# Softmax denominators summed ahead of the weighted values, norm centering moved from the activations into two weights, and a new order of the work

## What was changed

In the second attention the denominators (ones times the exponentials) are summed for both column halves before the weighted values, into two banks of their own, and their reciprocals are taken half by half; so are the division, the output linear, the residual sum, the last linear, the last sum and the stores (four in place of two). The centering of the two layer norms in front of the query weights and of the last weights is taken out of the activations: TensorE computes the column means of those two weights, VectorE subtracts them from the weights (two subtractions of 128x512), and the raw x is turned. Keys are scaled by their norm factor in place, and queries in the same instruction that applies their weights; both are then turned by plain transposes in place of products with a scaled diagonal. The RMS epsilon is a 257th column of the tile whose squares are summed, so GpSimd no longer adds it; constants that were applied there move to the scaling of the keys. Several `keep_busy` are gone, and all five lists stand in another order (also in the first attention, whose reordered lines are cut here).

```diff
@@ -296,21 +300,17 @@
                 P.tensor_tensor(rstd[s][b][:, :], ve[s][b][:, :], minus_half[:, :], ALU.pow)\
                     .then_inc(ln_rstd[s], 1)
-            def rms(ssq, ms, ready, times, made, rrms, done, b):
+            def rms(ssq, ready, rrms, done, b):
+                pool.wait_ge(halves, 1)
                 pool.wait_ge(ready, nth(ready, b, 1))
-                P.tensor_scalar(ms[b][:, :], ssq[b][:, :], times / D, times * EPS_RMS, ALU.mult, ALU.add)\
-                    .then_inc(made, 1)
-                pool.wait_ge(made, nth(made, b, 1))
-                pool.wait_ge(halves, 1)
-                P.tensor_tensor(rrms[b][:, :], ms[b][:, :], minus_half[:, :], ALU.pow).then_inc(done, 1)
+                P.tensor_tensor(rrms[b][:, :], ssq[b][:, :], minus_half[:, :], ALU.pow).then_inc(done, 1)
             def rms_k(b):
-                rms(ssq_k, ms_k, k_ssq, 1.0, k_ms, rrms_k, k_rrms, b)
+                rms(ssq_k, k_ssq, rrms_k, k_rrms, b)
             def rms_q(b):
...
             def exponent():
                 P.memset(minus_half[:, :], -0.5).then_inc(halves, 1)
+                for b in range(B):
+                    for t in (k_tok, q_tok):
+                        P.memset(t[b][:, D:D + 1], (D * EPS_RMS) ** 0.5).then_inc(eps_added, 1)
+            def mean_weights():
+                P.memset(mean_of[:, :], 1.0 / D).then_inc(mean_of_set, 1)
             def zeros():
...
@@ -577,10 +585,16 @@
                 V.tensor_copy(ident_b[:, :], ident).then_inc(consts_made, 1)
                 V.tensor_copy(pick[:, :], consts[:, PICK:PICK + C * PAIR]).then_inc(consts_made, 1)
+            def center_weights(n, w, bank):
+                dve.wait_ge(w_mean[n], 1)
+                V.tensor_tensor(w, w, bank[:, 0:D].unsqueeze(1).to_broadcast([128, C, D]), ALU.subtract)\
+                    .then_inc(w_centered[n], 1)
             def k_bias(b):
                 dve.wait_ge(kv_rows_in, 16)
                 dve.wait_ge(key_out, nth(key_out, b, 1))
-                V.tensor_tensor(k_tok[b][:, :], key_banks[b][:, 0:D], rows[:, K_B, :], ALU.add).then_inc(k_taken, 1)
+                V.tensor_tensor(k_tok[b][:, 0:D], key_banks[b][:, 0:D], rows[:, K_B, :], ALU.add).then_inc(k_taken, 1)
             def v_bias(b):
@@ -592,9 +606,10 @@
                                 rows[:, V_B, :].rearrange("n (u r d) -> n u r d", r=PAIR, d=HD), ALU.add)\
                     .then_inc(v_taken, 1)
-            def diagonal(rrms, diag, ready, done, b):
-                dve.wait_ge(ready, nth(ready, b, 1))
-                V.tensor_scalar(diag[b][:, :], ident, rrms[b][:, :], None, ALU.mult).then_inc(done, 1)
+            def scale_keys(b):
+                dve.wait_ge(k_rrms, nth(k_rrms, b, 1))
+                V.tensor_scalar(k_tok[b][:, 0:D], k_tok[b][:, 0:D], rrms_k[b][:, :], D * HD ** -0.5, ALU.mult, ALU.mult)\
+                    .then_inc(k_scaled, 1)
             def max_first(b, j, g):
                 dve.wait_ge(scored0, nth(scored0, b, GROUPS * j + g + 1))
@@ -689,7 +704,7 @@
                 dve.wait_ge(q_out, nth(q_out, b, 1))
                 dve.wait_ge(rows_in, 16)
                 dve.wait_ge(ln_rstd["Q"], nth(ln_rstd["Q"], b, 1))
-                V.scalar_tensor_tensor(q_tok[b][:, :], gen[b][:, 0:D], rstd["Q"][b][:, :], rows[:, Q_B, :],
+                V.scalar_tensor_tensor(q_tok[b][:, 0:D], gen[b][:, 0:D], rstd["Q"][b][:, :], rows[:, Q_B, :],
                                        ALU.mult, ALU.add).then_inc(q_taken, 1)
             def q1_weigh(b):
@@ -698,7 +713,9 @@
                 dve.wait_ge(wqk_made, 1)
                 dve.wait_ge(k_ssq, nth(k_ssq, b, 1))
-                V.tensor_tensor(q_weighted[b][:, :], q_tok[b][:, :], wqk[:, :], ALU.mult).then_inc(q_weighted_done, 1)
+                dve.wait_ge(q_rrms, nth(q_rrms, b, 1))
+                V.scalar_tensor_tensor(q_weighted[b][:, :], q_tok[b][:, 0:D], rrms_q[b][:, :], wqk[:, :], ALU.mult,
+                                       ALU.mult).then_inc(q_weighted_done, 1)
             def pair_second_queries(b):
...
@@ -722,32 +739,38 @@
                 dve.wait_ge(nm1, nth(nm1, b, 2 * half + 1))
                 V.tensor_tensor(parts[:, :, 1:8:2], own, parts[:, :, 0:8:2], ALU.subtract).then_inc(nm1, 1)
-            def divide_second(b):
+            def invert_second(b, c):
+                dve.wait_ge(den1, nth(den1, b, c + 1))
+                V.reciprocal(rec1[b][:, c * S:(c + 1) * S], den_banks[b][c][:, 0:S]).then_inc(rec1_done, 1)
+            def divide_second(b, c):
                 dve.wait_ge(pv1, nth(pv1, b, 1))
-                V.reciprocal(rec1[b][:, :], gen[b][:, D:2 * D]).then_inc(rec1_done, 1)
-                dve.wait_ge(rec1_done, nth(rec1_done, b, 1))
-                V.tensor_tensor(flat(att1T[b]), gen[b][:, 0:D], rec1[b][:, :], ALU.mult).then_inc(att1T_kept, 1)
-            def add_second(b):
-                dve.wait_ge(o_out, nth(o_out, b, 1))
+                dve.wait_ge(rec1_done, nth(rec1_done, b, c + 1))
+                V.tensor_tensor(att1T[b][:, c, :], gen[b][:, c * S:(c + 1) * S], rec1[b][:, c * S:(c + 1) * S],
+                                ALU.mult).then_inc(att1T_kept, 1)
+            def add_second(b, n):
+                half = slice(n * S, (n + 1) * S)
                 dve.wait_ge(x2ob_done, nth(x2ob_done, b, 1))
-                V.tensor_tensor(x3[b][:, :], gen[b][:, 0:D], x2_ob[b][:, :], ALU.add).then_inc(x3_done, 1)
-            def add_last(b):
-                dve.wait_ge(f_out, nth(f_out, b, 1))
+                dve.wait_ge(o_out, nth(o_out, b, n + 1))
+                V.tensor_tensor(x3[b][:, half], out_banks[b][n][:, 0:S], x2_ob[b][:, half], ALU.add).then_inc(x3_done, 1)
+            def add_last(b, n):
+                half = slice(n * S, (n + 1) * S)
                 dve.wait_ge(x3fb_done, nth(x3fb_done, b, 1))
                 dve.wait_ge(ln_rstd["F"], nth(ln_rstd["F"], b, 1))
...
-            diagonal(rrms_q, diag_q, q_rrms, q_diag, 0)
-            q1_weigh(0)
+            pair_second_queries(0)
             add_experts(1)
-            pair_second_queries(0)
             ln_moments('Q', x2_done, nth(x2_done, 1), 1)
-            ln_center('Q', 1)
             max_second(0, 0)
             max_second(0, 1)
+            max1_split(0, 0)
+            q_bias(1)
             max_second(0, 2)
-            q_bias(1)
-            max1_split(0, 0)
+            max_second(0, 3)
             q1_weigh(1)
-            max_second(0, 3)
-            diagonal(rrms_q, diag_q, q_rrms, q_diag, 1)
             max1_split(0, 1)
             pair_second_queries(1)
+            center_weights('F', fw[:, :, :], sc[2])
             max_second(1, 0)
             max_second(1, 1)
             max_second(1, 2)
+            max1_split(1, 0)
             max_second(1, 3)
-            max1_split(1, 0)
             max1_split(1, 1)
-            divide_second(0)
-            add_second(0)
+            invert_second(0, 0)
+            invert_second(0, 1)
+            divide_second(0, 0)
+            divide_second(0, 1)
+            add_second(0, 0)
+            add_second(0, 1)
+            invert_second(1, 0)
+            invert_second(1, 1)
+            divide_second(1, 0)
+            divide_second(1, 1)
             ln_moments('F', x3_done, nth(x3_done, 0), 0)
-            ln_center('F', 0)
-            divide_second(1)
-            add_second(1)
+            add_second(1, 0)
+            add_second(1, 1)
             ln_moments('F', x3_done, nth(x3_done, 1), 1)
-            ln_center('F', 1)
-            add_last(0)
-            add_last(1)
+            add_last(0, 0)
+            add_last(0, 1)
+            add_last(1, 0)
+            add_last(1, 1)
...
@@ -842,6 +871,15 @@
                     last = mm(out, xT[:, c, :], w[:, c, :], start=c == 0, stop=c == C - 1)
                 return last
+            def weight_means(n, w, bank, free, at):
+                pe.wait_ge(mean_of_set, 1)
+                pe.wait_ge(free, at)
+                pe.wait_ge(*weights_in[n])
+                for c in range(C):
+                    last = mm(bank[:, 0:D], mean_of[:, :], w[:, c, :], start=c == 0, stop=c == C - 1)
+                last.then_inc(w_mean[n], 1)
             def keep_busy(times, out, columns=512):
                 pe.wait_ge(idle_zeroed, 1)
@@ -867,15 +905,12 @@
                 pe.wait_ge(exp0, nth(exp0, 1, H0))
                 linear(kv_banks[b][:, D:2 * D], ctxT[b], kvw[:, :, D:2 * D]).then_inc(val_out, 1)
-            def turn_scaled(tok, diag, ready, done, b):
-                pe.wait_ge(ready, nth(ready, b, 1))
+            def turn_keys(b):
                 pe.wait_ge(v_taken, nth(v_taken, b, 1))
-                for c in range(C):
-                    last = mm(kv_banks[b][:, c * S:(c + 1) * S], tok[b][:, c * S:(c + 1) * S], diag[b][:, :],
-                              start=True, stop=True)
-                last.then_inc(done, 1)
+                if b == 0:
+                    pe.wait_ge(w_centered["Q"], 1)
```

(161 more changed lines are left out.)

80 lines of the change are left out of this document (41 added, 39 removed).

## What the kernel has to compute

```python
# x, ctx: (16, 128, 256) float32
def layernorm(x): return (x - mean(x)) / sqrt(var(x) + 1e-5)

x = x + attention8(layernorm(x), ctx, ctx)          # scores over the 256 columns, 8 heads of 16 rows
x = x + moe(layernorm(x))                           # 8 experts, top 2 by sigmoid, plus one shared expert
# second attention, 16 heads of 16 columns, 128 context tokens (all fall in the "img" part)
q = rms_norm(layernorm(x) @ q_w.T + q_b, norm_q_w)  # eps 1e-6
k = rms_norm(ctx @ k_img_w.T + k_img_b, norm_k_img_w)
v = ctx @ v_img_w.T + v_img_b
x = x + (softmax(q k.T / sqrt(16)) v) @ o_w.T + o_b
x = x + layernorm(x) @ (weight * scale_weight[:, None]).T + bias
```

## The kernel as it stood

| | |
|---|---|
| time, median of 3 runs | 80.73 us (79.73 to 82.16) |
| the profiled execution: its own time | 80.04 us |
| its span on the slowest core | 78.3 us (cores 77.7 to 78.3) |
| granted TensorE clock, mean by core | 0.984 to 1.0 |
| PE busy | 63.5 us, 81% |
| DVE busy | 52.3 us, 67% |
| ACT busy | 34.0 us, 43% |
| POOL busy | 17.5 us, 22% |
| 48 to 56 us: PE, DVE, ACT busy | 6.27, 6.78, 2.47 us; clock 1.00 |
| 64 to 72 us: PE, DVE, ACT busy | 6.00, 4.75, 2.44 us; clock 1.00 |
| 72 to 78.3 us: PE, DVE, ACT busy | 2.10, 2.06, 0.37 us; clock 0.91 |

### One profiled run, no edit

The page is one execution under the profiler, slowest core; times in us unless marked ns, Lnnn a source line. Parts: engine busy times, 40 slices in busy tenths (PEclk is TensorE's granted clock), DMA queues, the critical chain, the costliest instruction groups (busy, mean ns, idle before and its releaser), DMA issues.

```text
span 78.3 us, 1561 instructions; the slowest of 8 cores (77.7 to 78.3 us)
## 1 busy us (share of the span) xinstructions
PE 63.5 (81%) x573; PEld 38.5 (49%) x579; DVE 52.3 (67%) x148; ACT 34.0 (43%) x89; POOL 17.5 (22%) x44
## 2 busy tenths in 40 slices
PE   3996799789999999999799894778698999919340
PEld 2352222535434555658465673666386855707120
DVE  5344799998033561699997999779834993693340
ACT  0049720386916676536737718211675057010100
POOL 1014770000000153303000866260300000400640
PEclk9999999999999999999999999999999999999997
DMA  0910841699996798300000000000000000000012
GB/s 16 230 65 14 275 128 69 146 184 182 155 165 109 180 201 308 124 0 13 0 0 0 0 0 0 0 8 0 0 0 0 8 0 0 0 0 0 4 43 91
DMA packets 2167, 5.32 MB, mean 68 GB/s; under 512 B 368, under 2 KB 880, under 8 KB 2160
## 3 DMA queue, kind: packets, MB, share of 16 engines
q1 hardware_dynamic: 1728, 3.65, 17.2%
q0 software_dynamic: 432, 1.57, 12.5%
HBM read 6.54 MB, written 0.26 MB: 87 GB/s over the span
## 4 chain that ended last, share of the span: by engine, by line
issue 35%; PE 32%; DVE 13%; POOL 8%; ACT 8%; POOLq 0%; ACTq 0%
PE gen L842 5%; ACT probs L468 4%; DVE h_tok L680 3%; PE gen L1095 3%; PE up L1005 3%; PE gen L953 3%; PE gen L1100 2%; DVE rec L727 2%; PE gen L1025 2%; PE gen L837 2%; PE gen L1019 2%; PE sc L1066 1%; POOL rstdP L296 1%; PE up L1066 1%; POOL w L346 1%
## 5 line engine op out<-in xcount | busy, mean ns | idle before, releaser
L601 DVE TENSOR_REDUCE nmax<-sc 128x2 f32<-128x512 f32 x12 | 7.4, 682 | 0.3 <-PE sc L892 0.3
L849 PE MATMUL sc<-idle 128*128 128x512 bf16 (+1 forms) x16 | 6.0, 525 | 1.8 <-DVE idle L565 1.2
L892 PE MATMUL sc<-k_pair,xnP 32*128 32x512 f32 x24 | 5.8, 635 | 0.6 <-ACT k_pair L393 0.6
L712 DVE TENSOR_REDUCE nmax<-sc 128x4 f32<-128x512 f32 x6 | 3.8, 684 | 2.1 <-PE sc L1055 1.7
L292 POOL TENSOR_SCALAR veM<-mvM 128x1 f32<-128x1 f32 x2 | 0.4, 189 | 19.7 <-DVE mvM L550 19.7
L434 ACT ACTIVATE probs<-sc 128x512 f32<-128x512 f32 x6 | 3.3, 607 | 3.2 <-PE sc L939 3.2
L849 PEld LDWEIGHTS sc<-idle 128*128 128x128 bf16 x17 | 2.0, 125 | 5.1 <-issue 1.9
L953 PE MATMUL gen<-probs,val 128*32 128x256 f32 x64 | 4.3, 385 | 0.1
L928 PE MATMUL up<-q_pair,xc 32*128 32x512 f32 x12 | 4.2, 637 | 0.1
L292 POOL TENSOR_SCALAR veF<-mvF 128x1 f32<-128x1 f32 x2 | 0.7, 348 | 15.6 <-DVE mvF L550 15.6
L842 PE MATMUL sc<-kvw,ctxT 128*128 128x256 f32 x16 | 4.0, 386 | 0.0
(11 more groups left out here) (187 smaller groups left out, 167.0 us busy)
## 6 DMA issues: line engine op xcount, KB each, us to landing
w<-in_w POOLq DMA_DIRECT2D x3, 512.0 KB, 14.3
rows<-in_rows SPq DMA_DIRECT2D x1, 768.0 KB, 6.6
qof<-in_qof SPq DMA_DIRECT2D x1, 768.0 KB, 8.0
xc<-in_xc SPq DMA_DIRECT2D x2, 256.0 KB, 4.4
kvw<-in_kvw SPq DMA_DIRECT2D x1, 512.0 KB, 4.6
small<-in_small SPq DMA_DIRECT2D x1, 264.0 KB, 4.9
rows<-in_rows SPq DMA_DIRECT2D x1, 256.0 KB, 8.5
out_y<-probs SPq DMA_DIRECT2D x2, 128.0 KB, 2.0
```

Source lines behind the costliest of these rows:

```text
L601: V.tensor_reduce(nmax0[b][:, j, PAIR * g:PAIR * g + PAIR], score_banks[b][j][g][:, :].rearrange("m (p n) -> m p n", p=PAIR), AX.X, ALU.ma ...
L712: V.tensor_reduce(nmax1[b][:, 4 * r:4 * r + 4], second_banks[b][r][:, :].rearrange("p (h n) -> p h n", h=4), AX.X, ALU.max, negate=True).t ...
L849: mm(out[:, 0:columns], idle[:, 0:128], idle[:, 0:columns], start=True, stop=True)
L892: mm(score_banks[b][j][g][:, :], pair_rows(xn["P"][b], g)[:, j * 128:(j + 1) * 128], pair_rows(k_pair[b], g)[:, :, :].rearrange("r p n -> ...
```

## Expected

The prediction took one chain per entry, not a full engine, to bound the kernel where the change acts. It summed 80.73 - 2.7 (tail) - 1.0 (middle) = 77.0 us, range 75.0 to 79.3.

## Timing with the edit

New time over old: 0.9455, so faster.

The changed kernel takes 75.84 us, median of 4 runs (75.79 to 75.97); the ratio to the kernel before is 0.9455, 95% interval 0.9352 to 0.9558. Against 79.69 us the change saves 3.9 us. In some executions the cores of one die show a lower clock and the kernel takes longer; the ratios leave these executions out, and where they alter a median, that of the others, called counted, is given beside it.

The account below looks back on a forecast made before the run.

Parts of the forecast that it names:

- 2.7 in the tail: Tail of entry 1, after the last exponentials: all its gains less the cost of two more stores, 2.7 us.
- The mechanism: Where the change acts: one chain per entry bounds the kernel, so what leaves that chain leaves the time.
- 1.5 us by denominators first: Tail of entry 1: reciprocals start about 0.45 us after the first matmul, beside the weighted values, ending near 68.5, not 70.04.
- 0.4 by the output in halves: Tail: the output linear (1.15 us) starts under the second division and the residual sum overlaps it, 0.4 us.
- 0.8 by the centering: Tail: moments and centering leave the path to the last transpose; about 0.8 us of 1.0 stays.
- The last linear and the last sum by halves give 0.3 us: End of the tail: halving the last linear and sum gains 0.3 us, about what two more stores cost.
- Two more stores cost about 0.3 us: At the end: two more stores cost about the 0.3 us that the last linear and sum by halves give.
- The middle gains 1.0 us, because queries are turned ahead of the down projection: Middle: entry 0's scores start about 1.0 us earlier, entry 1's queries lose centering (0.36); with VectorE's changes counted, 1.0 us.
- VectorE pays two subtractions of 512 columns: Middle, against the gain: VectorE gets these two subtractions, while four diagonals go and two key scalings come; no separate size.
- The clock may fall to its lower level once idle matmuls go: Strongest rival: tail clock falls to 1.2 GHz, VectorE late in the middle; 82.5 us; slower by over 2% had chance 0.05.
- the mean clock of 0.91: Sparse last stretch of the kernel before: its clock of 0.91 was cited in support of the clock falling in the tail.

## Looking back

### Why the prediction was right, and which of its terms were not

The forecast was 77.0 us within 75.0 to 79.3; measured were 75.84. It priced the saving at 3.7 us, 2.7 in the tail and 1.0 in the middle, and took it from 80.73 us, the median of three runs of before (79.73 to 82.16). Against the 79.69 us that before took in the later comparisons the saving is 3.9 us; the spans of the slowest cores differ by 4.3 (78.3 to 74.0). The mechanism is as forecast: a chain for each entry, not a full engine, sets the time. That the sum fits is luck in good part. By medians of the cores the tail with its stores gave 1.0 us, not 2.7, and what lies ahead of it 3.9, not 1.0: two misses of opposite sign.

**The main cause.** The chains of the two entries wait less; the work is the same (PE 63.5 and 63.1 us busy, DVE 52.3 and 52.5). By medians of the cores the last exponential ends 3.9 us earlier, the chain from it to the last sum is 2.7 us shorter (9.7 to 7.0), and from the last sum to the end it takes 1.7 us longer (2.4 to 4.1).

**"The tail gains 1.5 us by denominators first, 0.4 by the output in halves, 0.8 by the centering": right in sum.** On core 2 the chain from the first denominator matmul to the last transpose lost 2.9 us, forecast 2.7. With denominators first alone on the kernel before, the stretch from last exponential to last sum lost 0.7 us and the time went from 79.69 to 78.78; the reciprocal had to wait for VectorE's centering of the other entry. With the old tail kept but the weights centered, and its two idle matmuls back, the stretch was 8.9 us in place of 9.7, so centering is worth 0.8 there, as forecast. In the halved tail it is worth more: with centering put back there and idle matmuls in place of the means' products, cores at full clock took 8.6 us, 1.6 more than the 7.0; the other order of the transposes in that kernel may be part of it. The 1.9 us between 8.9 and 7.0 are the denominators' place and the halves together.

**"The last linear and the last sum by halves give 0.3 us": wrong, they came out 0.3 us longer.** From the last transpose to the end of the last sum it took 2.57 us before and 2.83 after. In the new order the last linear of entry 0 runs between the last transpose and the last linear of entry 1, and VectorE then makes four half sums in a row, 68.13 to 69.82 us. Before, the last linear of entry 0 ran while TensorE would have waited for the centering, and only one sum of 0.48 us stood at the end. The order, more than the halves, may be what costs; no run separates them.

**"Two more stores cost about 0.3 us": the largest miss of the tail.** They cost 1.7 us by the traces and 2.0 by the times. With the stores whole again and all else changed the kernel took 73.84 us. Of the last of four stores of 64 KB, issued 0.45 us apart, a sixteenth (9 of 576 packets) comes 0.8 to 1.9 us behind the rest on every core. It starts within 0.01 us of the end of a packet of 8 KB from an instruction queue, which took 0.9 to 2.0 us; so what holds it back is, by these times, the instruction packet and not the number of stores. In the kernel with centering back on the activations, where on four cores such a packet took only 0.6 us and was through as the last store began, the end came 2.2 or 2.3 us behind the last sum with four stores too, as early as with two. Two stores of 128 KB show no late part. Why the 8 KB come at that moment stays open.

**"The middle gains 1.0 us, because queries are turned ahead of the down projection": right as far as it goes.** With this alone undone the kernel took 76.71 us in the counted executions, 0.9 more, and the last exponential ended 1.3 us later on cores at full clock. But it came 3.9 us earlier in all, not 1.0. The term that was missing is the first attention, which the sum did not price at all: with its old lists and their idle matmuls there, the kernel took 77.34 us, 1.5 more, since x1 of entry 1 came 1.7 us later, and the last exponential ended 2.0 us later. If the two add, about 0.6 us is left. The chains without centering ahead of the queries' turn are part of it (put back, the last exponential ended 1.0 us later on the cores that kept full clock). That keys and queries are scaled without diagonals, and the epsilon without a step of its own, was not undone in any run.

**"VectorE pays two subtractions of 512 columns": small, as assumed.** They take 0.68 us each, and VectorE's total hardly changed (52.3 and 52.5 us).

**"The clock may fall to its lower level once idle matmuls go": a real danger that this kernel just avoids.** The forecast took the mean clock of 0.91 in the last 6.3 us of before as a first sign. It is none: on that core the clock stood at 1.00 until 77 us, over 1 us behind the last sum. In the changed kernel the clock holds until the work is done. The products for the weights' means are two pieces of 1.1 us of TensorE work in its gaps; with the centering put back on the activations and these products gone, the clock fell in the middle and in the tail, and the kernel took 83.50 us. With idle matmuls in their place it took 79.26. With the old tail and no idle matmuls five of eight cores lost the clock at the last linears and the kernel took 77.66 us; two idle matmuls brought 76.43 (77.5 and 75.8 in the counted executions). Filled gaps are no guarantee: with the products in place, one core of eight still fell at 37 to 38 us in two kernels that share this stage with the changed one. The Trainium skill, TensorE: Matmul & The Clock Gate, "What's actually happening", says that the clock is set by how busy the engine has been recently; these runs agree in the main, at 1.0 with matmuls in the gap and 0.5 behind the gap without them on most cores.

### What to carry to other kernels

Where two chains interleave and no engine is full, price every reordered stage by the marks it moves, the early ones too: 1.5 us came from a part of the lists that looked unchanged. Halving the steps of the last chain pays where a half starts the next engine earlier; at its very end, look at what else stands in the order. When the end comes late behind the last store, look at the packets of all DMA queues, not only at the stores: here a packet of instructions stood in the pause, and whole stores got 2.0 us back. A short matmul may be worth more by the gap that it fills than by what it computes: look at TensorE's idle stretches and at the granted clock before you take one out.

### What was not expected of the hardware

- A store of 128 rows of 512 bytes behind three others had 9 of its packets land more than 1 us after the rest (at 72.5 to 73.0 us on core 2, the others done by 71.5), behind one 8 KB packet of instructions that took 1.43 us.
- The stores of 512-byte rows went at 136 to 146 GB/s with a DMA share of 0.48 to 0.50; those of 1,024-byte rows reached 250 GB/s and a share of 0.74 in half a microsecond. The first figure is the pace of issue (64 KB every 0.45 us is 146 GB/s, with the engines idle half of the time) and says nothing of what 512-byte rows can reach.
- An idle stretch of 1.67 us, or of 2 us beside the reciprocal, was followed by a granted clock of 0.5 on some cores and not on others running the same list; TensorE had been busy at 1.0 before it.
